# Weight and query blocks turned as pairs of 64-row transposes, and one projection unit moved into the first gate

## The chip, the cores and the metric

The kernel runs on one core of a Trainium2 chip. The metric is the device time of one execution in microseconds (us), the median of three runs. The names of the engines are those of the profile: PE is TensorE's matmul, PEld its weight load, DVE is VectorE, ACT is ScalarE, POOL is GpSimd, SP is SyncE, which only issues transfers here.

## The reference, cut to what matters

Four graph layers run one after the other on 64 nodes with 768 features, each with a residual and a layer norm. The change touches only the first, L0: two relational convolutions with a gate behind each.

```python
def _gate(h, q, Wg, bg, Wq, bq):                 # B = 8, N = 8 nodes, L = 64 queries, F = 768
    hg = jnp.einsum('bnf,gf->bng', h3, Wg[:, :F])
    qg = jnp.einsum('blf,gf->blg', q, Wg[:, F:]) + bg
    attn = jax.nn.sigmoid(hg[:, :, None, :] + qg[:, None, :, :])
    qi = jnp.einsum('bnlf,blf->bnf', attn, q)
    alpha = jax.nn.sigmoid(jnp.einsum('bnf,gf->bng', h3, Wq[:, :F]) + jnp.einsum('bnf,gf->bng', qi, Wq[:, F:]) + bq)
    return (alpha * jnp.tanh(qi) + (1.0 - alpha) * h3).reshape(B * N, F)

h = jax.nn.relu(_rgcn(x, W_rel1, W_root1, b1, src, dst, edge_type))
h = _gate(h, query_embs, Wg, bg, Wq, bq)
h = jax.nn.relu(_rgcn(h, W_rel2, W_root2, b2, src, dst, edge_type))
h = _gate(h, query_embs, Wg, bg, Wq, bq)
```

Wg and Wq are stored with the output feature first. A matmul needs the summed feature on the partitions, so every 128x128 block of both, and the queries q, must be turned. qg is the same in both gates and is computed once.

## The kernel before

Everything is float32 except small bf16 helpers. The order of the work of each engine is written out by hand, and semaphores tie the engines together.

**Turning.** A group is three blocks of 128x128, turned by `turn_blocks` (three transposes, L887) into columns 0 to 383 of one PSUM bank and copied out by `copy_group` (L389) on ACT or DVE. There are 56 groups, counted by the semaphore `turned`: 32 ahead of the first convolution (`G_C1`, `G_Q1`, `G_H` are the numbers at which the second half of Wg's query part, the later queries and Wg's node part begin) and 24 of Wq (`G_QH` on; `turn_wq`), of which the six of `EARLY` are turned right behind the convolution and the other 18 inside the first gate, at the tiles in `LATE_AT`. Of the first 32 groups ACT copies the even ones and DVE the odd ones, over four banks in turn; `wait_group_out` holds a group until the bank's earlier group is copied.

**Projection units.** qg is made in eight units of six chunks (`query_unit`, L990), two for each pair of batches; a chunk is one 128x128 by 128x384 matmul, which the profile shows as two passes. Units 0 to 4 run ahead of the convolution; unit 5 (`SPLIT_UNIT`) right ahead of the gate; the chunks of units 6 and 7 stand one behind each of the gate's tiles 0 to 5 and 7 to 12 (`UNIT_AT`).

**Between them** stand the edge counts (L1021), the turning of the adjacency blocks (L1032) and `mix` (L1006), which multiplies the nodes by the adjacency in two halves of 64 rows, each into its own bank. In `mix` the halves h = 0 and 1 stand next to each other. Then the convolution (`project`, L913) runs: 48 matmuls whose outputs are 64 partitions wide.

**The gate** has 32 tiles in each of the two layers. For a tile PE spreads hg over 128 partitions (L1078, two matmuls into a ring of two pairs of banks), DVE adds qg (L787), ACT takes the sigmoid (L603), and POOL (20 tiles of the first gate, L527) or DVE (12 tiles, L773, two tiles behind the add) multiplies by q. Every second tile, four behind, PE sums two products (L1104). The chunks of alpha's node part (`project(nodeT, WqT_h, ...)`, again L913, with a bias of L931 ahead) stand behind tiles 26 to 31 in the first gate (`ALPHA_AT`). After the last sum PE turns the result (L949), `keep_warm` matmuls (L965) filling pauses.

```python
ALPHA_AT = [{TILES - KC + k: k for k in range(KC)}, {12 + 3 * k: k for k in range(KC)}]
def group_bank(g):
    if g < G_QH:
        return 4 + g % 4
```

Of the kernel before, what the change touches and what calls it, by code (L numbers as in the profile page):

```python
# [6 lines left out]
ACT = mybir.ActivationFunctionType  # L7
# [5 lines left out]
P = 128  # L13
# [6 lines left out]
def gnn_kernel(nc: bass.Bass, a, out):  # L20
# [27 lines left out]
    with ExitStack() as ctx:  # L48
# [76 lines left out]
        HG = (4, 6)  # L125
        ADDEND = 5
        COUNTS, ADJ = 3, 0
# [7 lines left out]
        NODE_BANKS = (3, 1)  # L135

# [149 lines left out]
        def group_on_act(g):  # L286
            return g >= G_QH or g % 2 == 0
# [30 lines left out]
        EARLY = (0, 1, 2, 5, 6, 7)  # L318
        LATE = 2 * GROUPS - len(EARLY)
        LATE_AT = sorted([13 + 2 * k for k in range(LATE - GROUPS)] + [TILES - KC - GROUPS - 1 + k for k in range(GROUPS)])  # L320

        ALPHA_AT = [{TILES - KC + k: k for k in range(KC)}, {12 + 3 * k: k for k in range(KC)}]

        def late_groups(t):
            return len(EARLY) + sum(at < t for at in LATE_AT)

        def group_bank(g):
# [24 lines left out]
        def unit_bank(u):  # L352
            return u % 4 if u < SPLIT_UNIT else TRA + 1 if u == SPLIT_UNIT else TRB

# [28 lines left out]
        def copy_group(eng, g, done):  # L383
            dst = group_dst(g)
            eng.wait_ge(turned, g + 1)
            src = ps[:, group_bank(g), 0:HD]
            if G_Q0 <= g < G_C1 or G_Q1 <= g < G_H:
                src = src.rearrange("p (k l) -> p k l", k=JC)
# [143 lines left out]
        def _(act):  # L532
# [25 lines left out]
            copy_groups(0, G_Q1 + 2)  # L558
            act.wait_ge(deg_ready, 1)
            nc.scalar.activation(small[:, 9:10], small[:, 8:9], ACT.Sqrt).then_inc(sqrt_deg, 1)  # L560
            act.wait_ge(sqrt_deg, 1)
            nc.scalar.activation(small[:, 43:44], small[:, 9:10], ACT.Sigmoid)
            unit_copy(1)
            copy_groups(G_Q1 + 2, G_H)
            unit_copy(3)
            copy_groups(G_H, G_QH)
# [6 lines left out]
            for layer in range(2):  # L573
                mix_copy(layer)
                if layer == 0:
                    for k in range(len(EARLY)):
# [10 lines left out]
                for t in range(TILES):  # L587
                    T = layer * TILES + t
                    if layer == 0:
                        for k in range(late_groups(t + 1) if t else len(EARLY), late_groups(t + 2)):  # L590
                            copy_group(act, G_QH + k, turned_out_s)
                    if layer == 0 and UNIT_AT.get(t, (0, 0))[1] == KC - 1:
                        unit_copy(UNIT_AT[t][0])
# [54 lines left out]
        def _(dve):  # L648
# [30 lines left out]
            copy_groups(G_C1, G_Q1)  # L679
            dve.wait_ge(counts_done, 1)  # L680
# [7 lines left out]
            unit_copy(0)  # L688
            copy_groups(G_Q1, G_Q1 + 2)
# [612 lines left out]
```

## Time and profile before

| | us |
|---|---|
| median of three runs (287.75 to 288.59) | 287.77 |
| the profiled execution | 286.82 |
| its span in the trace | 284.9 |
| PE busy | 263.1 (92%) |
| DVE busy | 145.5 (51%) |
| ACT busy | 93.4 (33%) |
| POOL busy | 93.6 (33%) |

The profiled execution lies 1.92 us over its span and 0.95 us under the median. A row of a timeline begins with its start and its length, both in us; rows of one kind that follow each other are merged, and the x at the end says how many instructions. PE's durations include the way through the array, so the distance from one start to the next is shorter than a duration. An interval in square brackets is idle time ahead of the row, with what ended it. The shapes are rows*columns of the part of the array that is used, then the moving operand.

### The profile page before, as it was taken

How to read it: one execution, taken by the hardware profiler on the slowest of the kernel's cores; microseconds unless marked ns; L12 is line 12 of the kernel's file. 1: busy time of each engine (PE TensorE's matmuls, PEld its weight loads, DVE VectorE, ACT ScalarE, POOL GpSimd, SP SyncE). 2: the span in 40 equal slices, each digit the busy share in tenths (PEclk: the TensorE clock that was granted, in tenths of full speed). 3: DMA queues.
4: the chain of work that ended last, by engine and by line, in shares of the span. 5: the costliest groups of instructions: out<-in, count | busy, mean ns of one | idle time of the engine just before them, and what ended most of it. 6: DMA issues, size and time to landing. Idle time of an engine off the chain costs nothing.

```text
span 284.9 us, 3987 instructions
## 1 busy us (share of the span) xinstructions
PE 263.1 (92%) x1605; PEld 122.7 (43%) x1605; DVE 145.5 (51%) x252; ACT 93.4 (33%) x155; POOL 93.6 (33%) x80
## 2 busy tenths in 40 slices
PE   7999999999899989999996899999989979998994
PEld 7764854455345522344332223223434343433441
DVE  0835540019999998430148797983541135114512
ACT  2412420035759976020025656741200041003000
POOL 7480000004999998000035888950000000000000
PEclk9999999999999999999999999999999995999999
DMA  7999995992009856006999500000897090000001
GB/s 243 369 401 401 402 351 175 408 403 91 0 0 329 337 167 171 0 2 238 404 403 401 215 0 2 0 0 2 319 402 276 0 330 3 0 0 2 1 2 28
DMA packets 21028, 51.84 MB, mean 182 GB/s; under 512 B 4105, under 2 KB 4361, under 8 KB 21010
## 3 DMA queue, kind: packets, MB, share of 16 engines
q1 hardware_dynamic: 20400, 51.35, 48.7%
q10 hardware_dynamic: 610, 0.24, 0.4%
q8 instruction: 13, 0.21, 0.3%
q14 instruction: 5, 0.04, 0.0%
HBM read 51.39 MB, written 0.20 MB: 181 GB/s over the span
## 4 chain that ended last, share of the span: by engine, by line
PE 65%; DVE 16%; POOL 9%; issue 7%; ACT 2%; DVEq 0%; POOLq 0%; ACTq 0%
PE ps L913 26%; POOL prod L527 9%; PE ps L1204 6%; PE ps L990 6%; PE ps L887 4%; DVE prod L773 3%; PE ps L965 3%; DVE pre L787 3%; PE ps L1104 3%; PE ps L1078 3%; PE ps L1049 2%; PE ps L971 2%; DVE stack L759 2%; PE ps L1270 2%; PE ps L949 1%
## 5 line engine op out<-in xcount | busy, mean ns | idle before, releaser
L527 POOL TENSOR_TENSOR prod<-pre,qn 128x768 f32<-128x768 f32 x38 | 74.0, 1969 | 11.4 <-ACT pre L603 9.0
L787 DVE TENSOR_TENSOR pre<-ps,qg 128x768 f32<-128x768 f32 x49 | 45.6, 950 | 8.0 <-PE ps L1078 7.3
L603 ACT ACTIVATE pre<-pre 128x768 f32<-128x768 f32 x49 | 41.2, 847 | 18.8 <-DVE pre L787 17.9
L913 PE MATMUL ps<-W,nodeT 128*64 128x384 f32 x216 | 39.8, 504 | 0.0
L913 PE MATMUL ps<-W,prod 128*64 128x384 f32 x240 | 39.5, 487 | 0.0
L1078 PE MATMUL ps<-stack,bsel 96*128 96x384 bf16 x128 | 31.5, 329 | 5.2 <-DVE pre L787 2.8
L990 PE MATMUL ps<-W 128*128 128x384 f32 x96 | 34.7, 490 | 0.9 <-DVE W L389 0.7
L389 ACT COPY W<-ps 128x384 f32<-128x384 f32 x40 | 18.2, 482 | 40.1 <-PE ps L887 40.0
L1104 PE MATMUL ps<-prod,rsel 128*32 128x384 f32 x256 | 27.3, 497 | 3.1 <-POOL prod L527 2.2
L517 POOL COPY stack<-hi 32x384 bf16<-32x384 bf16 x4 | 2.2, 555 | 78.3 <-DVE hi L751 78.1
L913 PEld LDWEIGHTS ps<-W,prod 128*64 128x64 f32 x240 | 16.6, 137 | 21.1 <-issue 20.2
L965 PE MATMUL ps<-bsel 96*128 96x512 bf16 x81 | 23.6, 397 | 0.0
L1078 PEld LDWEIGHTS ps<-stack,bsel 96*128 96x128 bf16 x128 | 9.1, 97 | 33.8 <-DVE pre L787 14.1
L913 PEld LDWEIGHTS ps<-W,nodeT 128*64 128x64 f32 x216 | 14.6, 140 | 18.8 <-issue 18.7
L990 PEld LDWEIGHTS ps<-W 128*128 128x128 f32 x96 | 17.3, 190 | 10.9 <-issue 2.2
L887 PE MATMUL ps<-ident,W 128*128 128x128 f32 x144 | 19.8, 279 | 0.4 <-DVE W L389 0.3
L887 PEld LDWEIGHTS ps<-ident,W 128*128 128x128 f32 x144 | 17.0, 144 | 3.6 <-issue 0.8
L1204 PE MATMUL ps<-W,nodeT 128*64 128x384 f32 x96 | 17.1, 492 | 0.0
L743 DVE TENSOR_SCALAR hh<-ps 128x128 f32<-128x128 f32 (+1 forms) x4 | 1.2, 353 | 30.6 <-PE ps L913 30.6
L773 DVE TENSOR_TENSOR prod<-pre,qn 128x768 f32<-128x768 f32 x12 | 16.6, 1394 | 0.0
L389 DVE COPY W<-ps 128x384 f32<-128x384 f32 x16 | 8.8, 556 | 10.8 <-PE ps L887 9.8
L965 PEld LDWEIGHTS ps<-bsel 96*128 96x128 bf16 x81 | 7.1, 102 | 14.7 <-issue 9.7
(174 smaller groups left out, 230.2 us busy)
## 6 DMA issues: line engine op xcount, KB each, us to landing
W<-in_L_gnn_W SPq DMA_DIRECT2D x9, 2304.0 KB, 10.4
W<-in_L_gnn_W_rel SPq DMA_DIRECT2D x6, 2304.0 KB, 16.2
W<-in_L_gnn_Wg SPq DMA_DIRECT2D x4, 1152.0 KB, 11.9
W<-in_L_gnn_W_root SPq DMA_DIRECT2D x2, 2304.0 KB, 9.8
W<-in_L_gnn_Wq SPq DMA_DIRECT2D x4, 1152.0 KB, 8.0
qn<-in_L_gnn_query_embs SPq DMA_DIRECT2D x4, 384.0 KB, 11.1
xa<-in_x ACTq DMA_DIRECT2D x2, 96.0 KB, 7.5
out<-t SPq DMA_DIRECT2D x2, 96.0 KB, 2.2
```

Source lines behind the costliest of these rows:

```text
L389: ins = nc.vector.tensor_copy(dst, src) if done is turned_out_v else nc.scalar.copy(dst, src)
L527: nc.gpsimd.tensor_tensor(prod[:, T % PRODS, :], pre_of(T), qn[:, pair_and_node(t)[0], :], ALU.mult).then_inc(prod_p, 1)
L603: nc.scalar.activation(dst, src, ACT.Sigmoid).then_inc(sig_ready, 1)
L773: nc.vector.tensor_tensor(by_half(prod[:, T % PRODS, :]), src, by_half(qn[:, pair_and_node(T % TILES)[0], :]), ALU.mult).then_inc(prod_v, 1)
L787: nc.vector.tensor_tensor(dst, ring(T), by_half(qg[:, pair_and_node(t)[0], :]), ALU.add).then_inc(pre_ready, 1)
L887: ins = nc.tensor.transpose(ps[:, group_bank(g), at:at + P], src, ident[:, :])
L913: ins = nc.tensor.matmul(ps[c * N:(c + 1) * N, bank, 0:HD], T[:, j, col0 + h * N:col0 + (h + 1) * N], w[:, k, c * HD:(c + 1) * HD], start= ...
L965: nc.tensor.matmul(ps[:, bank, :], bsel[:, 0, :], bsel[:, 0:4, :].rearrange("p a b -> p (a b)"), start=True, stop=True, skip_group_check=True)
L990: ins = nc.tensor.matmul(ps[:, unit_bank(u), 0:HD], qT[:, k, p * P:(p + 1) * P], WgT_q[:, k, c * HD:(c + 1) * HD], start=(k == 0), stop=(k ...
L1078: ins = nc.tensor.matmul(ring(T)[:, c, :], bsel[:, t // 2, :], stack[:, c, t % 2, :], start=KINDS[T] not in TENSOR_ADD, stop=True)
L1104: ins = nc.tensor.matmul(ps[at:at + GN, ACC, 0:HD], rsel[:, s:s + GN], prod[:, (T - LAG - 1 + g) % PRODS, c * HD:(c + 1) * HD], start=(t = ...
L1204: ins = nc.tensor.matmul(ps[r * N:(r + 1) * N, c, 0:HD], nodeT[:, j, h * N:(h + 1) * N], W[SLOT[keys[r]]][:, k, c * HD:(c + 1) * HD], star ...
```

## The change

1. `turn_blocks` turns each block as two transposes of 64 rows: rows 0 to 63 go to the first bank of a pair of banks and rows 64 to 127 to the second. A group is then six transposes and fills 192 columns of each bank; `copy_group` reads both banks in one instruction. A group waits for the last earlier group with the same pair of banks. The first eight groups have three pairs, those up to `G_QH` two, `EARLY` three, the late ones one pair.
2. Ahead of the convolution single groups, or two, stand between chunks of the units. All twelve groups of Wg's node part and groups 9 to 11 and 13 are copied by ACT.
3. Units 0 to 3 run ahead of the convolution instead of 0 to 4, unit 4 is the one ahead of the gate, and the 18 chunks of units 5, 6 and 7 stand behind tiles 0 to 13 of the first gate, two each behind tiles 0, 3, 7 and 10.
4. The 18 late groups stand one behind each of tiles 14 to 31. Alpha's node part moves: bias and four chunks behind the last tile, between the last two sums, in place of three `keep_warm`; two chunks behind the gate.
5. ACT's early table load for the sigmoid moves behind `mix`. Two groups of Wq instead of three stand ahead of the turning of hh, four behind it.

```diff
-            return g >= G_QH or g % 2 == 0
+            return g >= G_H or g % 2 == 0 and g != G_C1 + 4 or G_C1 < g < G_C1 + 4 or g == G_Q1 - 1
...
-        EARLY = (0, 1, 2, 5, 6, 7)
-        LATE = 2 * GROUPS - len(EARLY)
-        LATE_AT = sorted([13 + 2 * k for k in range(LATE - GROUPS)] + [TILES - KC - GROUPS - 1 + k for k in range(GROUPS)])
-
-        ALPHA_AT = [{TILES - KC + k: k for k in range(KC)}, {12 + 3 * k: k for k in range(KC)}]
+        EARLY = KC
+        LATE = 2 * GROUPS - EARLY
+        LATE_AT = [TILES - LATE + k for k in range(LATE)]
+
+        ALPHA_AT = [{TILES + k: k for k in range(4)}, {12 + 3 * k: k for k in range(KC)}]
...
-            if g < G_QH:
-                return 4 + g % 4
-            return EARLY[g - G_QH] if g - G_QH < len(EARLY) else TRA + g % 2
+            if g < G_QH:
+                return ((4, 5), (6, 7))[g % 2]
+            if g < G_QH + EARLY:
+                return ((0, 1), (2, 3), (6, 7))[(g - G_QH) % 3]
+            return (4, 5)
...
-        SPLIT_UNIT = UNITS - 3
-        UNIT_AT = {t: (SPLIT_UNIT + 1 + i, k) for i in range(2) for k in range(KC) for t in [i * (KC + 1) + k]}
+        SPLIT_UNIT = UNITS - 4
+        UNIT_AT = {t: [] for t in range(TILES)}
+        for i in range(3 * KC):
+            UNIT_AT[i * (TILES - LATE) // (3 * KC)].append((SPLIT_UNIT + 1 + i // KC, i % KC))
...
-                at = 0
-                for src in blocks:
-                    ins = nc.tensor.transpose(ps[:, group_bank(g), at:at + P], src, ident[:, :])
-                    at += P
+                for before in same_banks(g):
+                    wait_group_out(pe, before)
+                for k, src in enumerate(blocks):
+                    for h, bank in enumerate(group_banks(g)):
+                        rows = slice(h * N, (h + 1) * N)
+                        ins = nc.tensor.transpose(ps[:, bank, k * N:(k + 1) * N], src[rows, :], ident[rows, rows])
...
+            for k in range(KC):
+                query_unit(2, [k])
                 turn_weight(G_H, "Wg_h", k)
+            for k in range(KC):
+                query_unit(3, [k])
+                turn_weight(G_H, "Wg_h", KC + k)
...
-                    if TILES <= t < TILES + LAG - 1:
-                        keep_warm(1, TRA if layer == 0 else 2 * ring_slot(2 * TILES - 3))
+                    if layer == 1 and TILES <= t < TILES + LAG - 1:
+                        keep_warm(1, 2 * ring_slot(2 * TILES - 3))
...
                 gate(layer)
+                if layer == 0:
+                    project(nodeT, WqT_h, TRB, first=False, last=False, chunks=range(4, KC))
```

PE's order in the part that turns Wg's node part, ahead of the mix (here a 128x128 transpose is L887, a chunk L990, the mix L1006). Before:

```order
L1032 MATMUL ps<-ident,prod 128x128 x4
L990 MATMUL ps<-W 128x384 x3
L887 MATMUL ps<-ident,qn 128x128 x12
L887 MATMUL ps<-ident,W 128x128 x36
L990 MATMUL ps<-W 128x384 x3
L1006 MATMUL ps<-adjT,xa 128x256 x6
L990 MATMUL ps<-W 128x384 x3
```

The same part in the change (64-row transposes are L903, a chunk L997, the mix L1013), its last rows:

```order
L1047 MATMUL ps<-ident,prod 128x128 x4
L997 MATMUL ps<-W 128x384
L903 MATMUL ps<-ident,W 128x64 x6
L997 MATMUL ps<-W 128x384
L903 MATMUL ps<-ident,W 128x64 x6
L997 MATMUL ps<-W 128x384
L903 MATMUL ps<-ident,W 128x64 x6
L1013 MATMUL ps<-adjT,xa 128x256 x6
L941 MATMUL ps<-biases,i 64x384 x2
```

Twelve groups that stood in one row stand one by one behind the twelve chunks of units 2 and 3, the adjacency blocks are turned among them, and no chunk stands around the mix.

PE's order at the end of the first gate (L1104 and L1111 sum the products, L931 and L913, in the change L941 and L923, are alpha's bias and chunks, L965 and L975 `keep_warm`). Before:

```order
L1078 MATMUL ps<-stack,bsel 128x384 x2
L913 MATMUL ps<-W,nodeT 64x384 x2
L1104 MATMUL ps<-prod,rsel 32x384 x4
L965 MATMUL ps<-bsel 128x512 x2
L1104 MATMUL ps<-prod,rsel 32x384 x4
L965 MATMUL ps<-bsel 128x512
L1104 MATMUL ps<-prod,rsel 32x384 x4
L965 MATMUL ps<-bsel 128x512
L949 MATMUL ps<-ident,t 128x128 x3
```

And in the change:

```order
L1086 MATMUL ps<-stack,bsel 128x384 x2
L903 MATMUL ps<-ident,W 128x64 x6
L1111 MATMUL ps<-prod,rsel 32x384 x4
L941 MATMUL ps<-biases,i 64x384 x2
L923 MATMUL ps<-W,nodeT 64x384 x4
L1111 MATMUL ps<-prod,rsel 32x384 x4
L923 MATMUL ps<-W,nodeT 64x384 x4
L1111 MATMUL ps<-prod,rsel 32x384 x4
L923 MATMUL ps<-W,nodeT 64x384 x4
L975 MATMUL ps<-bsel 128x512
L959 MATMUL ps<-ident,t 128x128 x3
```

The last tile is followed by a group instead of a chunk of alpha; the chunks stand around the last two sums and behind the last one.

## Rows read from the trace of the kernel before

**Rows 1.** The page: granted clock of TensorE in 40 slices of 7.12 us.
```profile
PEclk9999999999999999999999999999999995999999
```

**Rows 2.** Timeline of PE from 0 to 62 us: start, length, line, names, shapes.
```profile
1.54 4.95 PE L971 MATMUL ps<-ident 128*128 128x128 f32 x22 [1.54 <-POOL ident L473]
6.53 2.64 PE L887 MATMUL ps<-ident,W 128*128 128x128 f32 x18
...
32.17 4.09 PE L887 MATMUL ps<-ident,W 128*128 128x128 f32 x36
36.10 2.10 PE L990 MATMUL ps<-W 128*128 128x384 f32 x6
38.13 1.57 PE L1006 MATMUL ps<-adjT,xa 64*128 64x256 f32 x12
39.63 2.20 PE L990 MATMUL ps<-W 128*128 128x384 f32 x6
41.76 0.35 PE L931 MATMUL ps<-biases,i 96*64 96x384 bf16 x2
```

**Rows 3.** Timeline of PE's weight loads, 38 to 39.7 us.
```profile
38.13 1.16 PEld L1006 LDWEIGHTS ps<-adjT,xa 64*128 64x128 f32 x12 [0.55 <-issue]
39.62 0.19 PEld L990 LDWEIGHTS ps<-W 128*128 128x128 f32 x1 [0.33 <-issue]
```

**Rows 4.** Timeline of PE, 218.9 to 220 us.
```profile
218.49 0.81 PE L1204 MATMUL ps<-W,nodeT 128*64 128x384 f32 x4
219.24 0.58 PE L1211 MATMUL ps<-ident,qn 64*128 64x64 f32 x6
```

**Rows 5.** Timeline of PE's weight loads, 218.9 to 220 us.
```profile
219.23 0.44 PEld L1211 LDWEIGHTS ps<-ident,qn 64*128 64x128 f32 x6 [0.60 <-issue]
219.74 0.20 PEld L1204 LDWEIGHTS ps<-W,nodeT 128*64 128x64 f32 x4
```

**Rows 6.** Groups by line, 0 to 60 us: busy and mean, idle before.
```profile
L990 PE MATMUL ps<-W 128*128 128x384 f32 x60 | 20.8, 491 | 0.9 <-DVE W L389 0.7 <-ACT W L389 0.2
L389 ACT COPY W<-ps 128x384 f32<-128x384 f32 x21 | 9.8, 481 | 39.0 <-PE ps L887 38.9
L389 DVE COPY W<-ps 128x384 f32<-128x384 f32 x16 | 8.8, 556 | 10.8 <-PE ps L887 9.8
L571 ACT COPY prod<-ps 128x256 f32<-128x256 f32 x3 | 1.1, 372 | 2.6 <-PE ps L1006 2.5
```

**Rows 7.** Groups by line, 70 to 112 us, in the first gate.
```profile
L527 POOL TENSOR_TENSOR prod<-pre,qn 128x768 f32<-128x768 f32 x20 | 41.4, 2101 | 3.9 <-ACT pre L603 3.9
L787 DVE TENSOR_TENSOR pre<-ps,qg 128x768 f32<-128x768 f32 x31 | 28.8, 950 | 2.1 <-PE ps L1078 1.4 <-POOL prod L527 0.2
```

**Rows 8.** Timeline of PE in the first gate, tile 0 and tile 8.
```profile
68.09 0.49 PE L1078 MATMUL ps<-stack,bsel 96*128 96x384 bf16 x2
...
77.20 0.85 PE L1104 MATMUL ps<-prod,rsel 128*32 128x384 f32 x8
77.99 0.50 PE L1078 MATMUL ps<-stack,bsel 96*128 96x384 bf16 x2
78.32 0.81 PE L990 MATMUL ps<-W 128*128 128x384 f32 x2
```

**Rows 9.** Timeline of DVE, 68 to 92 us; the add of 87.98 is tile 14's.
```profile
86.43 1.63 DVE L773 TENSOR_TENSOR prod<-pre,qn 128x768 f32<-128x768 f32 x1
87.98 1.81 DVE L787 TENSOR_TENSOR pre<-ps,qg 128x768 f32<-128x768 f32 x2
```

**Rows 10.** Timeline of DVE, 110.6 to 117.8 us; this is the add of tile 31.
```profile
111.92 0.96 DVE L787 TENSOR_TENSOR pre<-ps,qg 128x768 f32<-128x768 f32 x1 [0.27 <-PE ps L1078]
```

**Rows 11.** Timeline of PE, 110.6 to 118.2 us, the end of the first gate.
```profile
112.61 0.85 PE L1104 MATMUL ps<-prod,rsel 128*32 128x384 f32 x8
...
115.67 0.85 PE L1104 MATMUL ps<-prod,rsel 128*32 128x384 f32 x8 [0.56 <-DVE prod L773]
...
116.93 0.77 PE L949 MATMUL ps<-ident,t 128*128 128x128 f32 x3
```

More of the change, by code:

```diff
@@ L575, in _ @@
                 if layer == 0:
-                    for k in range(len(EARLY)):
+                    act.wait_ge(sqrt_deg, 1)
+                    nc.scalar.activation(small[:, 43:44], small[:, 9:10], ACT.Sigmoid)
+                    for k in range(EARLY):
                         copy_group(act, G_QH + k, turned_out_s)
@@ L589, in _ @@
                     if layer == 0:
-                        for k in range(late_groups(t + 1) if t else len(EARLY), late_groups(t + 2)):
+                        for k in range(late_groups(t), late_groups(t + 1)):
                             copy_group(act, G_QH + k, turned_out_s)
-                    if layer == 0 and UNIT_AT.get(t, (0, 0))[1] == KC - 1:
-                        unit_copy(UNIT_AT[t][0])
+                        for u, k in UNIT_AT[t]:
+                            if k == KC - 1:
+                                unit_copy(u)
                     kind = KINDS[T]
@@ L983, in query_unit @@
             def query_unit(u, chunks=range(KC)):
[L984 to L987 removed]
+                if u >= 2 and chunks[0] == 0:
+                    wait_units_out(pe, min(u, SPLIT_UNIT + 2) - 1)
                 p, c = unit_pair(u), u % 2
@@ L1031, in _ @@
[L1031 to L1038 removed]
+            for k in range(KC):
+                wait_group_out(pe, k)
+            wait_groups_out(pe, G_C1)
@@ new lines, in _ @@
+            query_unit(0, range(JC))
+            for k in range(KC):
+                turn_weight(G_C1 - KC, "Wg_q", KC + k)
+                if k % 2 == 1:
+                    query_unit(0, [JC + k // 2])
+            turn_queries(G_Q1, PAIRS[1])
+            for k in range(KC):
+                wait_group_out(pe, G_C1 + k)
+                query_unit(1, [k])
+                if k % 3 == 0:
+                    turn_queries(G_Q1 + 2 + 2 * (k // 3), PAIRS[2 + k // 3])
+                if k == 1:
+                    wait_group_out(pe, G_C1 - 2)
+                    pe.wait_ge(hot_ready, 3)
+                    for c in range(EC):
+                        ins = nc.tensor.matmul(ps[:, COUNTS, 0:R * N], hot_dst[:, c, :], hot_src[:, c, :],
+                                               start=(c == 0), stop=(c == EC - 1))
+                    ins.then_inc(counts_done, 1)
@@ new lines, in _ @@
+            wait_groups_out(pe, G_Q1 + 2)
+            for k in range(KC):
+                query_unit(2, [k])
+                turn_weight(G_H, "Wg_h", k)
+            for k in range(KC):
+                query_unit(3, [k])
+                turn_weight(G_H, "Wg_h", KC + k)
+                if k == 2:
+                    pe.wait_ge(blocks_ready, 1)
+                    for r in range(R + 1):
+                        ins = nc.tensor.transpose(ps[:, ADJ, r * P:(r + 1) * P], blockd[:, r, :], ident[:, :])
+                    ins.then_inc(adj_turned, 1)
```

102 lines of the change are left out of this document (33 added, 69 removed).

## Prediction

> **What bounds the kernel now.** I read the page first: PE is busy for 92% of the span and TensorE's clock reads full but in one slice [rows 1], so what PE has to issue is the first thing to count. Then the timeline of PE up to the convolution [rows 2]: from 6.5 to 41.8 us it goes from one row to the next with 0.9 us of waits at the chunks [rows 6]. The convolution that follows is PE alone. So ahead of 41.76 us PE sets the end, and the change acts there. Then the first gate: POOL's 20 products fill 41.4 of the 42 us from 70 to 112, and DVE sat idle ahead of its adds for only 2.1 us [rows 7]. There POOL and DVE set the pace, PE is close behind: an extra piece of PE's work is free only up to that pace. Last the end of the gate, where DVE's last product releases PE's last sum [rows 11]. The second gate and the other layers are not touched.
>
> **Prices that the rows show.** A 128x128 transpose: 36 in 4.09 us, less the 0.27 by which the last outlasts its start, over 35: 0.109 us, a group 0.33 [rows 2]. A pass of a chunk: (2.10 - 0.49)/5 = 0.322, a chunk 0.645 [rows 2].
>
> A 64-row transpose stands in the trace too, but only in one half of the array: six have their loads in 0.44 us, (0.44 - 0.14)/5 = 0.06 apart [rows 5]. Two halves at once stand in the mix, with 256 moving columns: twelve passes in 1.57 us [rows 2]. Less 0.38 for the last and 0.10 for the first load, 1.09 us for five steps, 0.218 a step, and a step holds a pass of either half; 256 columns at the transposes' rate (0.109 for 128) are 0.218. So the halves run side by side. The price of a pair of 64-row transposes is not shown; its bounds are 0.06 (fully side by side) and 0.12 (one after the other). I take 0.065, since the mix is the nearest row: a group costs 0.195 instead of 0.33.
>
> **The price that speaks against it.** Look at where the array is cut differently from one row to the next. The chunk ahead of the mix ends its stream at 36.10 + 6 x 0.322 = 38.03, and the mix's first load starts at 38.13: 0.095 us in which PE does nothing, although loads otherwise start under the matmul ahead of them [rows 2, 3]. The mix's last step starts at 38.13 + 1.57 - 0.38 = 39.32 and streams to 39.53; the chunk's load starts at 39.62 [rows 3], again 0.09, and the chunk then pays its first load in the open: six passes take 2.20 where they took 2.10 [rows 2]. L1204 to L1211 shows the same: the last pass starts at 218.49 + 0.81 - 0.49 = 218.81, ends at 219.13, the next load is at 219.23 [rows 4, 5]. So going into 64-row work costs 0.095 + 0.06 for the load = 0.155, and back to a chunk 0.095 + 0.10 = 0.20. A visit costs 0.35 beside its groups. One group alone: 0.195 + 0.35 = 0.545 against 0.33 now. Two: 0.74 against 0.65. Only from three groups in a row on is there a gain, and the change puts most groups alone.
>
> The load is where a page can be weighed. The Trainium skill, "TensorE: Matmul & The Clock Gate", section "LDWEIGHTS (loading the stationary operand)", gives a load columns/1.2 ns whatever its rows: some 107 ns for 128 columns (an estimate by that page). Rows 5, with 0.06 between loads of 128 columns, contradict it; by the page a pair could not come faster than 0.107 and the total below would be some 5 us higher.
>
> **Ahead of the convolution.**
> - Groups 0 to 7 stand in one row. ACT (0.48) and DVE (0.56) alternate at copying [rows 6], so the third to eighth group come no faster than the copies: nothing gained, and the chunks start at 10.1 us as now.
> - The other 24 groups: 24 x (0.33 - 0.195) = -3.2.
> - Their visits: two groups, two, four, two, two, and twelve alone, 17, of which the last runs into the mix. The mix had one round trip of its own before, so 16 more: 16 x 0.35 = +5.6.
> - One unit less here: 6 x 0.645 = -3.9.
> - The mix now waits for the copy of the last group (0.2 to see it, 0.5 to copy: +0.7), which three chunks hid; the convolution waits for the copies of the mix (0.2 + 0.4 by the copy of 0.37 [rows 6]: +0.65), which the other three chunks hid.
> - The waits of now (0.9 [rows 6]) go, since the chunks between groups hide the copies, and so does the mix's return to a chunk (0.2): -1.1.
>
> Sum -3.2 + 5.6 - 3.9 + 1.35 - 1.1 = -1.25: the convolution's bias at 40.5 instead of 41.76 [rows 2]. ACT's twelve copies of 0.48 come 1.2 us apart and cost nothing; the sigmoid's table load moves to where ACT is idle. The six early groups save 0.8, pay one more visit (0.35) and one wait for a copy of about 0.3: within 0.2 of nothing.
>
> **First gate, tiles 0 to 13.** PE has, per tile, L1078 0.33, a chunk 0.645, and every second tile from 5 on L1104 with its way out 0.79 and in 0.09 [rows 8]. Now 18 chunks instead of 12: 14 x 0.33 + 18 x 0.645 + 5 x 0.88 = 20.6, so tile 14's hg is there 20.95 us after the gate's start; DVE began that add 87.98 - 68.09 = 19.9 after it [rows 8, 9]. That is +1.1 at least. Stepping through tile by tile it is more: the double chunks behind tiles 0, 3, 7 and 10 each make one add late by up to 0.65, and the product of 1.63 [rows 9] that DVE does every third tile then comes late too. I get +0.65 at tile 1, +1.1 at 4, +1.7 at 10, +2.0 at 14. Bounds: 1.1 and 2.3; I take 2.0. POOL and DVE set the pace behind, so nothing of it is won back.
>
> **Tiles 14 to 31.** Two tiles cost PE 2 x (0.33 + 0.155 + 0.195 + 0.11) + 0.88 = 2.5; POOL's 20 products of 2.1 for 32 tiles want 2.7 [rows 7]. PE keeps up. Alpha's chunks no longer delay the last hgs (0.27 of idle DVE ahead of tile 31 [rows 10], as much at tile 30): -0.4, so the last product ends 1.6 later.
>
> **The end of the gate.** From the end of L1104 at 112.61 + 0.79 = 113.4 PE waits now and the last sum ends at 116.46, 3.1 later [rows 11]. In the change bias 0.3, four chunks 2.6, two sums 1.4 and four switches 0.4 make 4.7 of PE alone, in which the wait for DVE is hidden. With the start of it about 1.2 late, the last sum is 2.8 late. Then two chunks, 1.4 with the switch, stand ahead of the turning that now only waits for DVE's two copies: +1.0. Gate in all +3.8.
>
> **Sum.** -1.25 + 0 + 3.8 = +2.5. The profiled execution (286.82) would become 289.3; the median (287.77) 290.3, or +0.9%. About 0.3% (0.9 us) is what a measurement of this kernel can tell from no change.
>
> **Rivals.**
> - *Switches are free here (faster).* Both the chunk and the transpose are float32 with 128 columns, and if the way back and forth hid under the work, the 16 visits would save 5.6 us: the convolution starts 6.5 earlier, the gate keeps +3.7 from its chunks and its end: 284.9. For it: nothing measured has single groups in between. Against: rows 2 to 5 show the pause at each of the three changes of cut. It decides below 0.2 us for a round trip. Chance 0.12.
> - *The gate swallows the unit (no difference).* If DVE and POOL catch up (its bound is +1.1) and the tail's chunks fit between the sums, the gate costs 1.3 and the total is 287.8. Against: POOL has 0.6 us free in 42. Chance 0.13.
> - *The halves don't run side by side (much slower; the change does not do what it says).* 0.12 a pair: 24 x 3 x 0.057 = +4.1 ahead of the convolution, +0.7 as groups 0 to 7 outlast their copies, +1 at the early ones, +1.5 in the gate: 297. Against: the mix. Chance 0.06.
> - *The clock stays low for longer.* The first 22 transposes take 4.95 us, 0.21 each, twice 0.109, so they and the first groups run at the lower level (1.2 GHz) and it rises under transposes alone [rows 2]. If half-array work with waits between let it rise only with the chunks, the first six chunks run at half rate: +2, 292.3. The Trainium skill, same page, "Part 4: PE-mode transpose", says that transposes do not count as busy for the clock; the rise in rows 2 contradicts it. Chance 0.03.
>
> **How the numbers follow.** The forecast has 0.66; its own range, with the pair at 0.06 to 0.075, tiles 0 to 13 at 1.1 to 2.3 and the tail off by 1 either way, is 288.6 to 292.2. The range given leaves out the faster and the serial case (0.18) and reaches over no difference: 286.9 to 293.0. Faster by over 0.3% is the first rival, 0.12; within 0.3% the second, 0.13; slower 0.75.
>
> **What would show it.** Right: starts of L903 0.065 apart in pairs; about 0.1 us from the end of a chunk's stream to a group's first load in the stretch of Wg's node part, so that a chunk and a group repeat every 1.2 us (without switches 0.84); L941 at 40.5; DVE idle behind PE in tiles 1 to 13; L1111 and L923 without a pause at the end, and the turning of t some 2.5 us later than 116.93. Wrong: a repeat under 1.0 us, or a gate no longer than now.

## The result and the profile after

The changed kernel takes 291.07 us (median of 20 runs, 286.68 to 302.24) where the kernel before took 287.88 on the same chip (20 runs, 284.1 to 288.9): a ratio of 1.0115, with a 95% interval of 1.0069 to 1.0161. It is slower, as forecast. The ratios, here and in the table below, leave out executions more than 1.5% over the fastest of their kernel and the medians do not, so that e4 can have a median 2% over the kernel before and a ratio of 1.0014. The profiled execution took 290.75 us, 1.95 over its span of 288.8.

Executions of one kernel differ by how many stretches of half clock they hold, each some 3 to 14 us long; therefore the fastest are compared too: 284.1 before, 286.68 after, +2.6. The page of the changed kernel shows two such stretches where [rows 1] show one:

```profile
PEclk9999999999999999999999599999999996999999
```

The timeline of PE up to the convolution, which answers to [rows 2] (start, length, line, names, shapes, idle ahead):

```profile
8.92 0.59 PE L903 MATMUL ps<-ident,qn 64*128 64x64 f32 x12 [0.36 <-DVE W L404]
10.25 2.17 PE L997 MATMUL ps<-W 128*128 128x384 f32 x6 [0.74 <-DVE W L404]
...
21.65 2.20 PE L997 MATMUL ps<-W 128*128 128x384 f32 x6
23.79 0.40 PE L903 MATMUL ps<-ident,W 64*128 64x64 f32 x6
24.12 0.91 PE L997 MATMUL ps<-W 128*128 128x384 f32 x2
24.96 0.40 PE L903 MATMUL ps<-ident,W 64*128 64x64 f32 x6
...
38.52 1.57 PE L1013 MATMUL ps<-adjT,xa 64*128 64x256 f32 x12 [1.05 <-ACT qg L571]
...
40.60 0.35 PE L941 MATMUL ps<-biases,i 96*64 96x384 bf16 x2 [0.51 <-DVE prod L752]
```

Here is the price of a change of cut, that is of going from work on all 128 rows of the array to work on 64-row halves or back. The six passes of 21.65 pay their first load (0.10) and stream for 6 x 0.322 = 1.93, to 23.68; the group's first load starts at 23.79 (next fence), 0.11 later. A group and a chunk repeat from 23.79 to 24.96: 1.17 us. A chunk after a group takes 0.91, where one in the uncut array took 0.81 [rows 8]. The weight loads of the same stretch, which answer to [rows 3, 5]:

```profile
23.79 0.26 PEld L903 LDWEIGHTS ps<-ident,W 64*128 64x128 f32 x6 [0.55 <-issue]
24.11 0.30 PEld L997 LDWEIGHTS ps<-W 128*128 128x128 f32 x2
```

Six loads in 0.26, one lasting 0.138: (0.26 - 0.14)/2 = 0.06 from pair to pair. Groups by line, 70 to 112 us, which answers to [rows 7]:

```profile
L542 POOL TENSOR_TENSOR prod<-pre,qn 128x768 f32<-128x768 f32 x20 | 40.4, 2048 | 6.3 <-ACT pre L618 3.5 <-PE ps L1111 2.8
L800 DVE TENSOR_TENSOR pre<-ps,qg 128x768 f32<-128x768 f32 x31 | 28.8, 951 | 4.1 <-PE ps L1086 3.8
```

POOL's idle time rose from 3.9 to 6.3 us and DVE's ahead of its adds from 2.1 to 4.1: PE is now late in the gate. In its second half, the timelines of PE and ACT show a wait that was not there before:

```profile
101.82 0.40 PE L903 MATMUL ps<-ident,W 64*128 64x64 f32 x6
102.20 0.50 PE L1086 MATMUL ps<-stack,bsel 96*128 96x384 bf16 x2
103.44 0.40 PE L903 MATMUL ps<-ident,W 64*128 64x64 f32 x6 [0.74 <-ACT W L404]
```

```profile
102.18 0.84 ACT L618 ACTIVATE pre<-pre 128x768 f32<-128x768 f32 x1 [0.84 <-DVE pre L800]
102.93 0.46 ACT L404 COPY W<-ps 128x384 f32<-128x384 f32 x1
```

When the group of 101.82 is turned, ACT has just begun a sigmoid, and the group's copy comes behind it, to 103.39. There is one pair of banks, so PE's next group stands still until 103.44. The end of the gate, which answers to [rows 11]:

```profile
112.35 0.85 PE L1111 MATMUL ps<-prod,rsel 128*32 128x384 f32 x8
113.14 0.35 PE L941 MATMUL ps<-biases,i 96*64 96x384 bf16 x2
...
116.93 0.85 PE L1111 MATMUL ps<-prod,rsel 128*32 128x384 f32 x8
117.72 1.51 PE L923 MATMUL ps<-W,nodeT 128*64 128x384 f32 x8
...
119.39 0.49 PE L959 MATMUL ps<-ident,t 128*128 128x128 f32 x3
```

No pause of PE is left there, and the turning of t starts 2.46 us later than before. From there on the programs are alike. The 1.4 us by which the two profiled executions differ further go with the clock. Busy time by window, first of the kernel before, then of the changed one (length, then busy time and count of PE, PEld, DVE, ACT and POOL, then PEclk, DMA share, GB/s):

```profile
157.60:164.40 6.80, 5.59 (x36) 1.88 (x34) 5.33 (x7) 4.73 (x6) 5.93 (x4) 1.00 0.45 174
```

```profile
157.60:164.40 6.80, 6.22 (x19) 2.02 (x20) 5.56 (x7) 4.33 (x6) 5.13 (x4) 0.54 0.76 297
```

The same 6.8 us of the second gate at full and at about half clock: 36 matmuls against 19.

### The profile page after: what moved, and what is told of

The parts are those of the page before. It is cut to its first block, busy times and chain, and to the rows that moved or that the text cites. A ratio compares the mean times of both kernels' runs of the same rounds, so it can differ in the third digit from the quotient of the medians.

```text
span 288.8 us, 4321 instructions
## 1 busy us (share of the span) xinstructions
PE 264.0 (91%) x1770; PEld 116.7 (40%) x1770; DVE 139.9 (48%) x243; ACT 97.4 (34%) x164; POOL 92.6 (32%) x80
## 4 chain that ended last, share of the span: by engine, by line
PE 70%; DVE 14%; ACT 6%; issue 6%; ACTq 2%; POOL 1%; DVEq 0%; POOLq 0%
PE ps L923 26%; PE ps L997 10%; PE ps L1212 6%; PE ps L1111 4%; PE ps L1086 4%; PE ps L903 4%; DVE pre L800 4%; DVE prod L786 4%; PE ps L975 3%; PE ps L1057 2%; ACT pre L618 2%; PE ps L1278 2%; PE ps L959 1%; POOL prod L542 1%; ACT W L404 1%
## 5 line engine op out<-in xcount | busy, mean ns | idle before, releaser
L618 ACT ACTIVATE pre<-pre 128x768 f32<-128x768 f32 x49 | 41.4, 845 | 19.2 <-DVE pre L800 18.2
L923 PE MATMUL ps<-W,prod 128*64 128x384 f32 x240 | 39.5, 487 | 0.0
L923 PE MATMUL ps<-W,nodeT 128*64 128x384 f32 x216 | 39.1, 502 | 0.0
L997 PE MATMUL ps<-W 128*128 128x384 f32 x96 | 38.4, 505 | 0.7 <-DVE W L404 0.7
L1086 PE MATMUL ps<-stack,bsel 96*128 96x384 bf16 x128 | 32.7, 339 | 4.8 <-DVE pre L800 2.0
L404 ACT COPY W<-ps 128x384 f32<-128x384 f32 x48 | 22.1, 476 | 36.8 <-PE ps L903 36.8
L1111 PE MATMUL ps<-prod,rsel 128*32 128x384 f32 x256 | 27.9, 509 | 0.4 <-DVE prod L786 0.4
L923 PEld LDWEIGHTS ps<-W,prod 128*64 128x64 f32 x240 | 17.9, 137 | 19.9 <-issue 19.0
L923 PEld LDWEIGHTS ps<-W,nodeT 128*64 128x64 f32 x216 | 14.9, 140 | 19.5 <-issue 19.4
L975 PE MATMUL ps<-bsel 96*128 96x512 bf16 x78 | 22.6, 397 | 0.0
L903 PE MATMUL ps<-ident,W 64*128 64x64 f32 x288 | 17.1, 236 | 5.3 <-ACT W L404 3.8
L903 PEld LDWEIGHTS ps<-ident,W 64*128 64x128 f32 x288 | 11.9, 138 | 21.2 <-ACT W L404 15.2
L997 PEld LDWEIGHTS ps<-W 128*128 128x128 f32 x96 | 16.2, 189 | 7.2 <-ACT W L404 0.8
L618 ACT ACTIVATE ps<-ps 128x768 f32<-128x768 f32 x14 | 11.0, 795 | 7.9 <-DVE ps L800 5.6
L786 DVE TENSOR_TENSOR prod<-ps,qn 128x768 f32<-128x768 f32 x14 | 13.3, 954 | 0.2 <-PE ps L1111 0.2
```

The lines of the kernel that those rows point to most:

```text
L404: ins = nc.vector.tensor_copy(dst, src) if done is turned_out_v else nc.scalar.copy(dst, src)
L618: nc.scalar.activation(dst, src, ACT.Sigmoid).then_inc(sig_ready, 1)
L786: nc.vector.tensor_tensor(by_half(prod[:, T % PRODS, :]), src, by_half(qn[:, pair_and_node(T % TILES)[0], :]), ALU.mult).then_inc(prod_v, 1)
L903: ins = nc.tensor.transpose(ps[:, bank, k * N:(k + 1) * N], src[rows, :], ident[rows, rows])
L923: ins = nc.tensor.matmul(ps[c * N:(c + 1) * N, bank, 0:HD], T[:, j, col0 + h * N:col0 + (h + 1) * N], w[:, k, c * HD:(c + 1) * HD], start= ...
L975: nc.tensor.matmul(ps[:, bank, :], bsel[:, 0, :], bsel[:, 0:4, :].rearrange("p a b -> p (a b)"), start=True, stop=True, skip_group_check=True)
```

## The experiments

All times below are from the start of the span of the profiled execution. "Bias" is the start of the convolution's bias, "gate" the stretch from the first hg to the turning of t.

| kernel | bias | gate | turning of t | median (fastest) us | ratio to before |
|---|---|---|---|---|---|
| before | 41.76 | 48.84 | 116.93 | 287.88 (284.1) | 1 |
| after | 40.60 | 52.43 | 119.39 | 291.07 (286.68) | 1.0115 [1.0069, 1.0161] |
| e1 whole blocks | 38.83 | 58.56 | 123.87 | 293.88 (292.94) | 1.0277 [1.0168, 1.0385] |
| e2 unit back | 43.60 | 50.91 | 120.87 | 292.15 (289.91) | 1.0177 [1.0086, 1.0268] |
| e3 late back | 43.57 | 54.12 | 124.04 | 294.06 (293.12) | 1.0264 [1.0175, 1.0353] |
| e4 by twos | 38.89 | 52.39 | 117.62 | 294.05 (286.80) | 1.0014 [0.9952, 1.0076] |
| e5 unit only | 39.04 | 51.25 | 116.63 | 286.44 (284.35) | 0.9981 [0.9932, 1.003] |
| e6 pairs only | 50.34 | 48.83 | 125.50 | 295.83 (293.45) | 1.0273 [1.0203, 1.0343] |
| e7 late whole | 42.67 | 50.75 | 119.77 | 288.72 (285.84) | 1.005 [1.0002, 1.0098] |
| e8 halves apart | 42.62 | 56.60 | 125.59 | 297.24 (295.52) | 1.033 [1.0255, 1.0404] |
| e9 threes, late whole | 39.68 | 49.83 | 115.86 | 284.19 (281.84) | 0.9931 [0.9886, 0.9975] |
| e10 threes only | 38.12 | 60.18 | 124.65 | 293.78 (288.34) | 1.0123 [1.0035, 1.0212] |
| e11 threes, whole | 38.21 | 49.80 | 114.50 | 284.37 (282.01) | 0.9867 [0.983, 0.9905] |

In e3, e6, e7, e8 and e9 the profiled execution has a stretch of half clock around 9 to 16 us: the six passes ahead of the groups, 2.17 us long in the changed kernel, take 3.9 to 4.2. Their bias is to be read some 2 us earlier (3 in e3; in e6 some 4, since a second stretch lies at 39 to 46 and the six passes of 43.08 take 3.70 there).

### e1: blocks whole, the order kept

```
-                    for h, bank in enumerate(group_banks(g)):
-                        rows = slice(h * N, (h + 1) * N)
-                        ins = nc.tensor.transpose(ps[:, bank, k * N:(k + 1) * N], src[rows, :], ident[rows, rows])
+                    ins = nc.tensor.transpose(ps[:, group_banks(g)[0], k * P:(k + 1) * P], src, ident[:, :])
...
```

> The changed kernel with its order kept, but every block turned as one 128x128 transpose into one bank (the first of the pair). Theory (changes of cut): 24 groups ahead of the convolution cost 24 x 0.135 = 3.2 us more and 16 round trips of 0.35 = 5.6 less, so the convolution's bias starts near 38.3 instead of 40.6; in the gate the visits are hidden, the end of the gate stays as it is; the turning of t starts near 117 instead of 119.4, and the time is about 2.3 us under the changed kernel, 288.5. Rival (the pairs are neutral or better, the loss is the moved unit): bias at 40.6 or later, time 290.8 or more.

The timeline of PE in e1:

```profile
26.00 0.49 PE L899 MATMUL ps<-ident,W 128*128 128x128 f32 x3
26.33 0.81 PE L993 MATMUL ps<-W 128*128 128x384 f32 x2
26.98 0.49 PE L899 MATMUL ps<-ident,W 128*128 128x128 f32 x3
```

A group and a chunk repeat every 0.98 us with whole blocks, 1.17 with pairs, though the pairs themselves are faster. Bias came 1.77 us earlier (2.3 were expected): between single groups the changes of cut cost more than the pairs save. The total was missed: the gate took 6 us more than in the changed kernel. The timelines of DVE and of PE in the gate:

```profile
90.26 2.50 DVE L784 TENSOR_TENSOR prod<-pre,qn 128x768 f32<-128x768 f32 x1
```

```profile
93.69 0.50 PE L1082 MATMUL ps<-stack,bsel 96*128 96x384 bf16 x2 [1.50 <-DVE pre L798]
94.93 0.90 PE L899 MATMUL ps<-ident,W 128*128 128x128 f32 x3 [0.74 <-ACT W L402]
95.76 1.51 PE L1107 MATMUL ps<-prod,rsel 128*32 128x384 f32 x8
```

A product on DVE takes 2.50 us beside POOL's (a median of 1.57 over the twelve before the change, 1.63 in [rows 9]). DVE's add is late, PE stands 1.50 us, then 0.74 for a copy, and then the granted clock is at half from 94.5 to 101.3: eight sum matmuls in 1.51 us, where they took 0.85.

Up to that product the gate is nearly the changed kernel's: counted from the first hg, the product starts at 24.95 us in e1 and at 24.81 in the changed kernel, where it takes 0.95:

```profile
91.77 0.95 DVE L786 TENSOR_TENSOR prod<-pre,qn 128x768 f32<-128x768 f32 x1
```

The same product takes 0.95 in e4 and e7, and 2.51 to 2.65 in e3, e8 and e10. So the gates of e1, e3, e8 and e10 in the table each hold a product of 2.5 us or more, which no other version's gate does (2.35 at most), and their extra length cannot be read as the price of what was edited alone.

### e2: the unit back ahead of the convolution

```
-        SPLIT_UNIT = UNITS - 4
+        SPLIT_UNIT = UNITS - 3
+            query_unit(4, range(JC))
...
+            query_unit(4, range(JC, KC))
```

> The changed kernel with one unit (4) back ahead of the convolution, half before and half behind the mix, unit 5 ahead of the gate, and 12 chunks instead of 18 behind tiles 0 to 13. Theory: the bias starts 3.9 - 1.3 = 2.6 us later, near 43.2 (the unit costs its six chunks but hides the last copy and the mix's copies again); the gate's tile 14 comes 2.0 us earlier relative to the gate's start, the end of the gate stays; in all +0.6 us, 291.4. Rival (all of the loss is the moved unit): the time falls back to 287.9.

The unit also leaves the gate: 12 chunks stand behind tiles 0 to 13 instead of 18. Bias at 43.60 and a gate 1.52 shorter: ahead of the gate the unit costs 3.0 us (with the waits around the mix gone), in the gate 1.5. So in the changed kernel the move wins 1.5 us up to the turning of t, and the rival, that it is all of the loss, is out; how much it wins depends on the gate it is moved into, as e5 shows.

### e3: the late groups whole in two banks, copied at their own tile

```
-            return (4, 5)
+            return (4 + g % 2,)
-        LATE_AT = [TILES - LATE + k for k in range(LATE)]
+        LATE_AT = sorted([14 + 2 * k for k in range(LATE - GROUPS)] + [14 + k for k in range(GROUPS)])
```

> The changed kernel ahead of the gate and in tiles 0 to 13; the 18 late groups as whole 128x128 blocks in two single banks behind tiles 14 to 25, alpha's chunks behind tiles 26 to 31, the keep-warm matmuls back. Theory: bias at 40.6 as in the changed kernel; the last sum some 1 us earlier (four chunks out of PE's way at the end, but tile 31 0.4 later) and the two chunks behind the last sum gone (1.0): the turning of t at about 117.4, the time 288.9. Rival (the gate is late only because of the chunks in tiles 0 to 13): turning of t at 119 and 290.6.

The gate did not get shorter but longer (54.12). It was no clean undoing: ACT still copies a group at the group's own tile, while the kernel before copies one tile ahead, ahead of that tile's sigmoid. PE's timeline in e3, where PE waits 1.20 us for an add and then 0.74 for a copy (once more, 0.93 and 0.74, at 108.20 and 109.44), all at full clock:

```profile
98.30 0.50 PE L1093 MATMUL ps<-stack,bsel 96*128 96x384 bf16 x2 [1.20 <-DVE pre L803]
99.54 0.55 PE L905 MATMUL ps<-ident,W 128*128 128x128 f32 x3 [0.74 <-ACT W L407]
```

### e7: as e3, with the copies one tile ahead

```
-                        for k in range(late_groups(t), late_groups(t + 1)):
-                            copy_group(act, G_QH + k, turned_out_s)
...
+                        for k in range(late_groups(t + 1) if t else EARLY, late_groups(t + 2)):
+                            copy_group(act, G_QH + k, turned_out_s)
```

> The changed kernel with the last groups turned whole in two banks that take turns, behind tiles 14 to 25, ScalarE copying each one tile ahead as before the change, alpha at tiles 26 to 31. Ahead of the gate all is as in the changed kernel. If the late gate's loss comes from the single pair of banks and the switches there: bias at 40.6 us as in the changed kernel, the turning of t near 117.3 us (119.39 in the changed kernel), time 1.5 to 2.5 us under that of the changed kernel. The rival, that the late gate is bound by VectorE either way: turning of t at 119 us or later and no difference in time.

These lines alone separate e7 from e3. The gate fell from 54.12 to 50.75, and no wait of 0.74 is left in it. 1.56 of these 3.37 us are the length of the product named under e1 (2.51 us in e3, 0.95 in e7): ACT's new order also moves POOL's product beside it, which in e7 waits for its sigmoid until 0.97 us behind the start of DVE's. Against the changed kernel, which has the short product too, the gate is 1.68 shorter; that is the price of the late copies together with whole blocks in two banks and with alpha's place, which no run separates.

The ratio to before fell from 1.0115 to 1.005, some 1.9 us, but the two intervals overlap, and the fastest executions lie 0.84 us apart (286.68 and 285.84). e7's ten runs end at 290.78; those of the changed kernel reach 302. Each of the six other versions with late copies at their own tile (e1, e2, e3, e4, e8, e10) has runs over 292 us, too; of those with copies one tile ahead, before, e5, e7, e9 and e11 have none (e6 has, but it starts its gate 9 us late). So the late copies go with a longer gate, and with executions that hold more half clock; that the second follows from the first is not shown.

### e4 and e10: longer runs of groups

```
-            for k in range(KC):
-                query_unit(2, [k])
+            for k in range(0, KC, 2):
+                query_unit(2, [k, k + 1])
                 turn_weight(G_H, "Wg_h", k)
+                turn_weight(G_H, "Wg_h", k + 1)
...
```

> The changed kernel with the twelve groups of Wg's node part in twos behind two chunks instead of one by one. Theory: six round trips of 0.35 less, -2.1 us, and the last two copies, both ACT's, end 0.4 later ahead of the mix: the bias starts near 38.9 and the time is 289.2. Rival (a change of cut costs nothing by itself, the pause is a wait for the copies): bias at 40.6 or later.

```
+            for run in range(4):
+                for k in range(3):
+                    turn_weight(G_H, "Wg_h", 3 * run + k)
+                for k in range(3):
+                    query_unit(2 + run // 2, [3 * (run % 2) + k])
...
```

> The changed kernel with the early groups in runs of three with three chunks behind each and nothing else changed: a repeat of three groups and three chunks with one change of cut in place of three. By the price of a change of cut, bias near 37.5 to 38.2 us (ones 40.60, twos 38.89), the late gate as in the changed kernel, the turning of t near 116.5 to 117 us, time 2.5 to 3 us under that of the changed kernel. The rival, that from twos to threes nothing more is won because the copies of a run bound it: bias at 38.8 us or later.

e10 has three pairs of banks for these groups, where ones and twos have two. PE's timeline in e4, then in e10:

```profile
26.56 0.59 PE L903 MATMUL ps<-ident,W 64*128 64x64 f32 x12
27.08 1.56 PE L997 MATMUL ps<-W 128*128 128x384 f32 x4
28.57 0.59 PE L903 MATMUL ps<-ident,W 64*128 64x64 f32 x12
```

```profile
26.35 0.78 PE L905 MATMUL ps<-ident,W 64*128 64x64 f32 x18
27.06 2.20 PE L999 MATMUL ps<-W 128*128 128x384 f32 x6
29.19 0.78 PE L905 MATMUL ps<-ident,W 64*128 64x64 f32 x18
```

For each group with its chunk: 1.17 us alone, 2.01/2 = 1.005 in twos, 2.84/3 = 0.947 in threes. These three lie on 0.84 + 0.33/n, n groups in a row: 0.33 for the round trip, and 0.84 for a chunk and a group, which with the 0.645 of a chunk leaves 0.195 for the group. Whole blocks: 0.975 whatever n. They cross at n = 0.33/(0.975 - 0.84) = 2.4. Bias followed (40.60, 38.89, 38.12), and e4's turning of t came 1.77 us earlier.

The times show none of this. e4's ten executions are four of 286.80 to 288.84 us and six of 293.88 to 297.14; the profiled one took 288.84, and the fastest is no faster than the changed kernel's (286.68). e10's are two of 288.3 to 288.4 and eight of 292.6 to 296.3, and its profiled one, at 296.01, is of the eight. Its gate has the long product (24.80 us behind the first hg, as in e4) and half clock from 95 to 109 us:

```profile
89.27 2.65 DVE L788 TENSOR_TENSOR prod<-pre,qn 128x768 f32<-128x768 f32 x1
```

So the two gates of the table, 52.39 and 60.18, are not to be compared. Both versions left the late gate as it was, and both missed the time expected in most executions.

### e5: the unit's move alone, in the kernel before

```
-        SPLIT_UNIT = UNITS - 3
+        SPLIT_UNIT = UNITS - 4
...
-            query_unit(4, HALF1)
...
-            query_unit(4, HALF2)
```

> The kernel before with the move of the projection units alone: one unit more inside the first gate (18 chunks behind tiles 0 to 13), none of its chunks around the mix; all blocks turned whole, the late groups and alpha as before. If the units' move only shifts work from ahead of the gate into it: the convolution's bias starts near 39.1 us (41.76 before), the gate takes 1.4 to 2 us more, the turning of t starts at 115.8 to 116.2 us (116.93), and the time is 0.5 to 1.2 us under that of before. The rival, that six more chunks inside the gate cost more there than they do ahead of it: the turning of t at 118 us or later and a time over that of before.

Bias at 39.04, as expected, but the gate took 2.41 us more, not 1.4 to 2: the turning of t came 0.3 us earlier, and no difference can be measured in the time. Tile 14's hg came 21.36 us after the first, 18.63 before the change.

### e6: pairs alone, in the order of before

```
-                return 4 + g % 4
+                return 4 + 2 * (g % 2)
...
+                        for h in range(2):
+                            rows = slice(h * N, (h + 1) * N)
+                            ins = nc.tensor.transpose(ps[:, group_bank(g) + h, k * N:(k + 1) * N], src[rows, :], ident[rows, rows])
```

> The kernel before in its own order, with the first 32 groups' Wg_h blocks turned as two 64-row transposes into two pairs of banks in turn, no chunk between them. If a pair itself saves the time of a transpose but each switch of the cut costs a drain and an exposed load, nothing is switched between these groups, and what bounds them is the copies and the banks: about 0.48 us for a group where it was 0.33, bias near 45 to 46.5 us (41.76 before), time +3 to +5 us. The rival, that pairs of rows gain wherever they stand: a group at 0.25 us or less, bias at 39 to 41 us, time -1 to -3 us.

PE's timeline in e6:

```profile
35.68 0.59 PE L894 MATMUL ps<-ident,qn 64*128 64x64 f32 x12 [0.48 <-ACT W L393]
36.74 0.58 PE L894 MATMUL ps<-ident,W 64*128 64x64 f32 x12 [0.47 <-ACT W L393]
37.71 0.67 PE L894 MATMUL ps<-ident,W 64*128 64x64 f32 x12 [0.38 <-ACT W L393]
```

Two groups come every 1.0 us, 0.5 for each, where whole blocks in four banks took 0.33, and each pair of groups waits for a copy first. A pair needs two banks, so half as many groups are under way, and the copies set the pace. Less its half clock, bias lies near 46.5, at the upper end of what was expected. In the changed kernel no group of 23.79 to 37.08 waits: the chunks between the groups hide the copies. Pairs without interleaving, in two pairs of banks, lose to the copies, and single interleaved groups lose to the changes of cut.

### e8: the halves apart

```
-                for k, src in enumerate(blocks):
-                    for h, bank in enumerate(group_banks(g)):
+                for h, bank in enumerate(group_banks(g)):
+                    for k, src in enumerate(blocks):
```

> The changed kernel with the halves of a group's blocks apart: the three transposes of rows 0 to 63 first, then the three of rows 64 to 127. If only neighbouring instructions on different rows run side by side, just one pair in a group does so and the other four transposes stand in line: each early group takes about 0.17 us more (or up to 0.24), bias near 43.5 to 46 us (40.60 in the changed kernel), time +3 to +5 us. The rival, that the two row halves run as queues of their own whatever the order: bias at 40.6 us and no difference in time.

PE's timeline in e8:

```profile
25.71 0.41 PE L903 MATMUL ps<-ident,W 64*128 64x64 f32 x6
26.05 0.91 PE L997 MATMUL ps<-W 128*128 128x384 f32 x2
26.89 0.41 PE L903 MATMUL ps<-ident,W 64*128 64x64 f32 x6
```

The rival held: three transposes of the upper rows and then three of the lower ones take 0.41 us as against 0.40, and the repeat is 1.18. Neighbours in the program need not be the ones that run side by side. Bias equals that of e7 (42.62 and 42.67), which has the same stretch of half clock ahead. The time is another matter: all four runs of e8 are over 295 us. Its profile has the long product (2.62 us) and half clock from 99.5 to 109.7 in the gate, behind the same late copies; whether the order of the halves has a part in that stays open.

### e9 and e11: a version that beats both

e9 joins runs of three, e7's late gate and the units over 15 tiles; e11 is e9 with whole blocks:

```
+                return ((2, 3), (4, 5), (6, 7))[(g - G_H) % 3]
...
+        LATE_AT = [16 + k * 11 // LATE for k in range(LATE)]
+        ALPHA_AT = [{28: 0, 29: 1, 30: 2, 31: 3, 32: 4, 34: 5}, {12 + 3 * k: k for k in range(KC)}]
...
+            UNIT_AT[i * 15 // (3 * KC)].append((SPLIT_UNIT + 1 + i // KC, i % KC))
```

> The changed kernel with three mendings at once: the early groups turned as pairs in runs of three (three pairs of banks) with three projection chunks behind each run, so that a third of the changes of cut is left; the units inside the gate spread over 15 tiles; and the late groups turned whole behind tiles from 16 on, copied one tile ahead. If each change of cut costs what it did in the runs before (a step from ones to twos took 1.7 us off), the convolution's bias starts near 37.5 to 38.2 us (40.60 in the changed kernel, 41.76 before) where no stretch of half clock falls ahead of it, and the gate to the turning of t takes 49.2 to 51 us (52.43 in the changed kernel, 48.84 before): 3 to 5 us under the changed kernel and 1 to 2.5 us under the one before, a ratio of 0.991 to 0.997. The rival, that what is won ahead of the gate is given back in it whatever is done there: a gate of 52 us or more and a ratio of 1.000 or over.

```
-                return ((2, 3), (4, 5), (6, 7))[(g - G_H) % 3]
+                return (2 + 2 * ((g - G_H) % 3),)
...
```

> The version of e9 with every block turned whole, as one 128x128 transpose into the first bank of its pair; order of the work, units and late groups as there. By the price of a change of cut (about 0.34 us with what hangs on it) and of a pair (about 0.06 us against 0.11 for a whole block), a run of three groups costs 0.90 us as pairs and 0.96 us whole, a run of two 0.72 and 0.64: over the stretch ahead of the convolution nothing is left between them. Bias within 0.5 us of e9's, and the time within 1 us of e9's. The rival, that in runs long enough the pairs are worth their saving (about 0.05 us for each block, some 2 us over the 36 groups): bias 1.5 us later than e9's or more, time 1.5 to 2 us over e9's.

PE's timeline in e11:

```profile
26.11 1.15 PE L909 MATMUL ps<-ident,W 128*128 128x128 f32 x9
27.09 2.10 PE L1008 MATMUL ps<-W 128*128 128x384 f32 x6
29.03 1.15 PE L909 MATMUL ps<-ident,W 128*128 128x128 f32 x9
```

Both beat the kernel before, by 0.7% and 1.3% against the runs beside them; their own medians lie 0.2 us apart (284.19, 284.37, on two chips), so between pairs and whole blocks nothing is to be told. A run of three with its chunks takes 2.92 whole and 2.84 in pairs. The gain is a bias at 38.21 (in e9, less its 1.7 us of half clock, about 38.0) with a gate only 1 us longer than before. Most of the early part is the moved unit: e5, which has it without interleaving, has its bias at 39.04, so runs of three bring 0.8 us more, and single whole groups (e1, 38.83) 0.2. The gate is 1.45 us shorter than e5's, by units over 15 tiles and the places of the late groups and alpha, which no run separates.

## Why the prediction was right, and where it was off

- **The prices.** A pair at 0.065, a group at 0.195 and a round trip at 0.35 were read from three other places of the trace. The runs of one, two and three groups give 0.195 and 0.33.
- **Ahead of the convolution.** Bias forecast at 40.5, measured 40.60. That is closer than its terms, and in part luck. The forecast counts 17 visits; the trace has 18 rows of groups behind the first chunks, six of two groups (12.35 to 21.13) and twelve of one. So 17 visits were added and not 16: at 0.35 they would make 5.95, at the measured 0.33 they make the 5.6 of the forecast. The mix waits 1.05 us, of which the way in is 0.1 (forecast +0.7, so 0.25 over), and the bias 0.51 (forecast 0.65). What ends the mix's wait is not the copy of the last group, as forecast, but ACT's copy of unit 3's projection (37.89 to 38.38), which stands behind it. The Trainium skill's rule on loads ("TensorE: Matmul & The Clock Gate", "LDWEIGHTS (loading the stationary operand)") is contradicted here too, as a distance between loads: 0.06 from pair to pair for loads of 128 columns, though a single one lasts 0.138.
- **The first rival, switches free.** Ruled out by e1: without them bias is 1.77 us earlier. The Trainium skill, "TensorEngine Tiling (Array Packing)", "Key Properties", says that changing the tiling mode drains the array and gives no price; the trace agrees, with 0.11 us of silence ahead of the first load at 23.79.
- **Tiles 0 to 13.** Tile 14's hg 20.6 us after the gate's start, measured 20.72 (66.96 to 87.68). Its add came 1.4 later, not 2.0, since DVE caught up more than the tile by tile stepping allowed; the end of DVE's last product, forecast 1.6 later, came 1.5 later.
- **Tiles 14 to 31.** "PE keeps up" was true of its time (23.1 us between the hgs of tiles 14 and 31, 24.66 before), but the step counted busy time alone: 2.5 of 2.7 us for two tiles. It left out that with one pair of banks a group has to wait for the copy of the one ahead, which can stand behind a sigmoid. Seven of the 18 groups wait, 0.15 to 0.74 us and 3.1 us in all, and none of it was forecast. e7 shows their price together with that of the tail and of the pairs in the gate, 1.7 us.
- **The end of the gate.** Turning of t forecast 2.5 later, measured 2.46; the gate +3.8, measured +3.59. Within it the last sum ended 2.4 later against the gate's start (forecast 2.8) and the turning came 1.2 behind that (forecast 1.0): the misses are small and of opposite sign.
- **The second rival, the gate swallows the unit.** The gate's +3.59 rules it out, and e5 shows it for the unit alone: of the 2.72 us that its move wins ahead of the gate, 2.41 come back inside. The argument against it was too strong, though: the 41.4 us are whole products, and inside the 42 us POOL is busy for 40.4, so that 1.6 are free and not 0.6.
- **The third rival, halves one after the other.** Ruled out: one, two and three groups last 0.40 (24.96), 0.59 (8.92) and 0.78 us (6.47), so a group adds 0.19 and a pair 0.063, not 0.12.
- **The fourth rival, the clock.** Not in the profiled execution: its first six passes take 2.17 us (10.25), at full clock. But it was not idle talk. Half clock around 9 to 16 us stands in five of the nine profiles of versions whose early groups are pairs (e3, e6, e7, e8, e9) and in none of the four with whole blocks there (before, e1, e5, e11), and bias comes some 2 us later with it. That the clock starts low is read from the rate alone: the page's clock row reads full from the first slice on.
- **The sum.** +2.5 forecast, +2.6 between the fastest executions and 3.2 between the medians (290.3 forecast, 291.07 measured, compared with 287.88 beside it). The 0.6 between is the clock: more executions of the changed kernel hold further stretches of half clock (they reach 302 us, those of before 288.9), and that no term of the sum had.

## To carry to other kernels

A change of the array's cut has a price of its own (here 0.33 us for the way there and back), so count the visits before the savings: cut work in the array pays only in runs long enough, here three groups, and then 0.08 us a run. When work is moved between the steps of another loop, count not only its busy time but also who copies it out, what stands ahead of that copy on its engine, and how many banks are free until then; copying one tile ahead made the gate 3.4 us shorter from e3 to e7, product and waits together, more than the pairs gave in any version here. And measure a piece of interleaving with and without the trick it was made for: here the moved unit and the gate's order paid, the interleaving in runs of three some 0.8 us, and the trick nothing that the times show.

## What the hardware showed unexpectedly

- The two row halves run side by side even when all instructions of one stand ahead of those of the other (e8: six transposes in 0.41 us, against 0.40).
- Half clock in the first gate came behind longer waits of PE: 1.50 and 0.74 us of idle time up to 94.93 in e1 and half clock from 94.5 on, for 6.8 us, in which everything of PE takes twice as long; 1.74 and 0.74 ahead of 10 us in e8; 1.77 and 0.74 ahead of 14 us in e10, and once more behind 1.11 and 0.74. But e3 stood 1.20 and 0.74 us, and the changed kernel 0.74 three times, at full clock. That the waits cause it is not shown: between e3 and e7 the medians lie 5.3 us apart, of which 3.4 is a gate at full clock in both profiles, and e3's half clock lies elsewhere, at 9 to 16, 162 to 170 and 244 to 252 us. e6, with its copies one tile ahead, has a stretch in the second gate (162 to 169), and e4, with late copies, has none there. What decides in a single execution stays open.
- A product on DVE took 0.94 to 2.65 us beside POOL's, by how the two meet (e10's longest is 2.65, e1's 2.50). The fifth of the gate starts 24.80 us behind the first hg both in e4, where it takes 0.95, and in e10, where it takes 2.65, after gates whose rows on PE, DVE, ACT and POOL agree to 0.01 us up to there. So it is not a shift of a microsecond ahead of the gate that changes this; what does stays open, and it is one reason why early wins don't arrive whole.
